# Own values carried to their queries by transfers, in a sparse-attention block on 8 cores

### What is the reference?

```python
mask[i, i] = True; mask[i, i - step] = True for step in 1, 2, 4, ... while i - step >= 0
h = layernorm(x) * (1 + ca) + sa
q, k, v = (h @ W_qkv + b_qkv)             # 16 heads of 16
attn = softmax(where(mask, q k^T * 16**-0.5, -inf))
x = x + ga * ((attn @ v) @ W_proj + b_proj)
h = layernorm(x) * (1 + cb) + sb
x = x + gb * (base(h) + shared(h) + top2_experts(h))
```

### What does the change do?

The own values of each half are copied seven times by DMA inside SBUF, each time SHIFT[k] partitions up, into a cleared buffer for half 0 and into buffers of weights that are no longer needed for half 1. Each copy is cut into a part whose row count is a multiple of 16 and a rest, which makes 22 transfers; a transfer moves 2 KB per partition. The near products then read the copies at the query's own partition, so `shift_probs` is gone (30 matmuls), `attend` transposes with the identity, and five clock-holding matmuls are dropped. The normalised near probabilities are written straight to PSUM by a separate multiplication after that of the far ones. The scores of half 0 run in one stretch, ahead of the value projection that stood among them; several neighbouring pieces of the order on TensorE, GpSimd and ScalarE are moved with it. VectorE clears half of the partitions of the first copy buffer at the start.

```diff
--- before.py
+++ after.py
@@ -109,10 +109,11 @@
         keys_back = sb("keys_back", [P, HALVES, BACK_SLOTS * P])
         vals = sb("vals", [P, SLOTS * D])
         prod = [[sb(f"prod{h}_{k}", [P, HALVES * PW]) for k in range(ND)] for h in range(PARTS)]
+        vshift0 = sb("vshift0", [P, NV - 1, PT * D])
         scoresT = [sb(f"scoresT{h}", [P, 512]) for h in range(PARTS)]
         probs = [sb(f"probs{h}", [P, ND, PH]) for h in range(PARTS)]
         smax = [sb(f"smax{h}", [P, 3, PH]) for h in range(PARTS)]
-        ssum = [sb(f"ssum{h}", [P, 2, PH]) for h in range(PARTS)]
+        ssum = [sb(f"ssum{h}", [P, 1, PH]) for h in range(PARTS)]
         xb = xs[:, BACK_SLOTS:SLOTS, :]
 
         def per_piece(name, shape):
@@ -169,6 +170,10 @@
         gates = sb("gates", [P, 2, D])
 
 
+        vshift1 = ([wqkv_sb[:, :, :].rearrange("p k n -> p (k n)")[:, n * PT * D:(n + 1) * PT * D] for n in range(3)]
+                   + [wmod_sb[:, k, :] for k in range(HALVES)]
+                   + [wmodT_sb[:, n * PT:(n + 1) * PT, :].rearrange("p c n -> p (c n)") for n in range(2)])
+        vshift = [[vshift0[:, n, :] for n in range(NV - 1)], vshift1]
         pS = [bank(f"pS{h}") for h in range(PARTS)]
         pQ = ctx.enter_context(nc.psum_tensor("pQ", [P, HALVES, 512], F32))
         pO = [pQ[:, h, :] for h in range(PARTS)]
@@ -207,7 +212,8 @@
         qkv_done, qkp_done, scores_full, scoresT_done, stok_full = (sem(n) for n in (
             "qkv_done", "qkp_done", "scores_full", "scoresT_done", "stok_full"))
         ssub_done, exp_done, probs_done = (sem(n) for n in ("ssub_done", "exp_done", "probs_done"))
-        shifted, queries_done = sem("shifted"), sem("queries_done")
+        spread_done, queries_done, clear_done = sem("spread_done"), sem("queries_done"), sem("clear_done")
+        moved = [[sem(f"moved{h}_{k}") for k in range(1, NV)] for h in range(PARTS)]
         pvv_done, pvp_done, presum_done, attn_full, attnT_done = (sem(n) for n in (
             "pvv_done", "pvp_done", "presum_done", "attn_full", "attnT_done"))
         y_full, x1_done, h2_full, h2T_done, down_full = (sem(n) for n in (
@@ -244,6 +250,11 @@
 
             slot = BACK_SLOTS + h * PT - (DIST[k] if k >= NV else 0)
             return vals[:, slot * D:(slot + PT) * D].rearrange("p (a d) -> p a d", d=DH)
+
+        def moves(shift):
+
+            whole = (P - shift) // 16 * 16
+            return [(0, whole)] + ([(whole, P - shift - whole)] if whole < P - shift else [])
 
         def key_fills(h, k):
 
@@ -300,6 +311,24 @@
                              (rb_sb[:, :], rb.rearrange("(a n) -> a n", a=1).broadcast_to([P, E])),
                              (lower_sb[:, :, :], lower)):
                 sp.dma_start(dst, src).then_inc(ld_ffn, 16)
+
+            def move_values(h):
+                sp.wait_ge(val_read, VALS.index((OWNG, h)) + 1)
+                if h == 0:
+                    sp.wait_ge(clear_done, 1)
+                else:
+                    sp.wait_ge(whi_done, len(SPLIT))
+                    sp.wait_ge(wlo_done, len(SPLIT))
+                    sp.wait_ge(mod_full, 1)
+                    sp.wait_ge(mcols_done, 2 * HALVES)
+                own = vals[:, (BACK_SLOTS + h * PT) * D:(BACK_SLOTS + (h + 1) * PT) * D]
+                for k in range(1, NV):
+                    for first, rows in moves(SHIFT[k]):
+                        sp.dma_start(vshift[h][k - 1][first + SHIFT[k]:first + SHIFT[k] + rows, :],
+                                     own[first:first + rows, :]).then_inc(moved[h][k - 1], 16)
+
+            move_values(0)
+            move_values(1)
             for i, (h, t, n) in enumerate(PIECES):
                 sp.wait_ge(out_done, i + 1)
                 sp.dma_start(out_v[:, h * PT + t:h * PT + t + n, :], out_sb[i][:, :, :]).then_inc(stored, 16)
@@ -409,20 +438,18 @@
             own_norm(2)
             weights_rest(SPLIT[2])
             other_norm(3)
-            for h, k in QK_P[:-2]:
+            for h, k in QK_P:
                 qk_product(h, k)
             gate_columns()
-            for h, k in QK_P[-2:]:
-                qk_product(h, k)
             pool.wait_ge(gates_done, 1)
             pool.wait_ge(ld_scaled, 64)
             gated_bias()
             residual_bias(0)
-            scale(wproj_sb[:, :, :], HALVES, 0)
-            residual_bias(1)
             pv_products(0, PV_P[:3])
             presum(0)
             pv_products(0, PV_P[3:])
+            scale(wproj_sb[:, :, :], HALVES, 0)
+            residual_bias(1)
             pv_products(1, PV_P[:3])
             presum(1)
             pv_products(1, PV_P[3:])
@@ -558,12 +585,12 @@
             hT_whole(0, 1)
             values_out(2, 1)
             keys_out(0)
+            scores_out(0)
             values_out(1, 1)
-            scores_out(0)
             gates_out()
-            values_out(1, 0)
             exponentials(0)
             scores_out(1)
+            values_out(1, 0)
             exponentials(1)
             values_out(0, 0)
             values_out(0, 1)
@@ -692,24 +719,26 @@
                     .then_inc(dve_step, 1)
                 dve.wait_ge(dve_step, steps[0])
                 steps[0] += 1
-                v.reciprocal(ssum[h][:, 1, :], ssum[h][:, 0, :]).then_inc(dve_step, 1)
+                share = pS[h][:, 512 - PH:512]
+                v.reciprocal(share, ssum[h][:, 0, :]).then_inc(dve_step, 1)
                 dve.wait_ge(dve_step, steps[0])
-                v.tensor_tensor(probs[h][:, :, :], probs[h][:, :, :],
-                                ssum[h][:, 1, :].unsqueeze(1).broadcast_to([P, ND, PH]), ALU.mult)\
-                    .then_inc(probs_done, 1)
+                v.tensor_tensor(probs[h][:, NV:ND, :], probs[h][:, NV:ND, :],
+                                share.unsqueeze(1).broadcast_to([P, NP, PH]), ALU.mult).then_inc(probs_done, 1)
+                v.tensor_tensor(pK[h][:, 0:NV * PH].rearrange("p (o g) -> p o g", o=NV), probs[h][:, 0:NV, :],
+                                share.unsqueeze(1).broadcast_to([P, NV, PH]), ALU.mult).then_inc(spread_done, 1)
 
             def pv_products(h, ks):
                 for k in ks:
-                    if h == 0 and k == 0:
-                        dve.wait_ge(probs_done, 1)
-                        dve.wait_ge(val_read, value_fills(0, 0))
-                        pr = probs[0][:, 0, :]
+                    dve.wait_ge(spread_done, h + 1)
+                    if k == 0:
+                        dve.wait_ge(val_read, value_fills(h, 0))
+                        near = values_at(h, 0)
                     else:
-                        dve.wait_ge(shifted, h + 1)
-                        dve.wait_ge(val_read, value_fills(h, 0))
-                        pr = pK[h][:, k * PH:(k + 1) * PH]
+                        dve.wait_ge(moved[h][k - 1], 16 * len(moves(SHIFT[k])))
+                        near = vshift[h][k - 1].rearrange("p (a d) -> p a d", d=DH)
+                    pr = pK[h][:, k * PH:(k + 1) * PH]
                     v.tensor_tensor(prod[h][k][:, :].rearrange("p (a d) -> p a d", d=DH),
-                                    pr.unsqueeze(2).broadcast_to([P, PH, DH]), values_at(h, k), ALU.mult)\
+                                    pr.unsqueeze(2).broadcast_to([P, PH, DH]), near, ALU.mult)\
                         .then_inc(pvv_done, 1)
 
             def residual(i):
@@ -797,6 +826,7 @@
                                 x1[i][:, :, :], ALU.add).then_inc(out_done, 1)
 
             v.memset(warm_sb[:, :], 0.0).then_inc(warm_set, 1)
+            v.memset(vshift0[0:SHIFT[NV - 1], :, :], 0.0).then_inc(clear_done, 1)
             stats_slots(0)
             negated_means(0)
             stats_slots(1)
@@ -823,9 +853,9 @@
             qk_products(1, 0, NV)
             softmax_front(0)
             softmax_back(0)
-            pv_products(0, PV_V[:1])
+            pv_products(0, PV_V[:2])
             softmax_front(1)
-            pv_products(0, PV_V[1:4])
+            pv_products(0, PV_V[2:4])
             softmax_back(1)
             pv_products(0, PV_V[4:])
             pv_products(1, PV_V)
@@ -1019,15 +1049,6 @@
                     ins = t_.transpose(pS[h][:, n * P:(n + 1) * P], scoresT[h][:, n * P:(n + 1) * P], ident)
                 ins.then_inc(stok_full, 1)
 
-            def shift_probs(h):
-
-
-                pe.wait_ge(probs_done, h + 1)
-                for k in range(1 - h, NV):
-                    ins = t_.matmul(pK[h][:, k * PH:(k + 1) * PH], circ_sb[:, SHIFT[k]:SHIFT[k] + P],
-                                    probs[h][:, k, :], start=True, stop=True)
-                ins.then_inc(shifted, 1)
-
             def attend(i, ks):
 
                 h, first, n = PIECES[i]
@@ -1041,13 +1062,11 @@
                         pe.wait_ge(pvv_done, NV * h + PV_V.index(k) + 1)
                     else:
                         pe.wait_ge(pvp_done, NP * h + PV_P.index(k) + 1)
-                    shift = SHIFT[k] if k < NV else 0
```

(26 more changed lines are left out.)

### What did one profiled run look like?

How to read it: one execution, slowest core, us unless ns; L and a number is a source line. 1 busy time by engine, 2 the same in 40 slices (tenths; PEclk the granted TensorE clock), 3 DMA queues, 4 the chain that set the end, 5 groups by cost and what they waited for, 6 DMA issues and landing times.

```text
span 74.3 us, 1378 instructions; the slowest of 8 cores (73.6 to 74.3 us)
## 1 busy us (share of the span) xinstructions
PE 67.4 (91%) x485; PEld 52.6 (71%) x485; DVE 54.6 (74%) x157; ACT 30.5 (41%) x59; POOL 43.4 (58%) x61
## 2 busy tenths in 40 slices
PE   3999697998779999999999999999999998999930
PEld 1333394885768895566965999889979995798710
DVE  1085305995558999999277999999997948989640
ACT  0615038908999994603642235000120335272200
POOL 6028006769449999989199799799990503400000
PEclk9999999999999999999999999999999999999999
DMA  0977999999442000000000000000000000000043
GB/s 4 241 162 200 303 249 336 264 312 296 144 109 30 15 4 0 0 0 0 0 9 0 0 0 0 13 0 0 0 0 0 0 0 4 0 0 13 0 184 99
DMA packets 5258, 5.56 MB, mean 75 GB/s; under 512 B 1145, under 2 KB 4610, under 8 KB 5250
## 3 DMA queue, kind: packets, MB, share of 16 engines
q1 hardware_dynamic: 4962, 5.46, 25.6%
q10 hardware_dynamic: 288, 0.00, 0.2%
HBM read 4.93 MB, written 0.52 MB: 73 GB/s over the span
## 4 chain that ended last, share of the span: by engine, by line
PE 68%; DMA 9%; ACT 9%; DVE 4%; issue 3%; POOL 2%; SPq 1%; ACTq 0%; POOLq 0%
PE pQ L1049 10%; DMA wmod_sb<-in_wmod 9%; PE pA L984 8%; PE pA L938 8%; PE pS L1011 8%; PE pS L1027 4%; PE pA L1061 4%; PE pQ L1092 4%; PE pA L1049 3%; ACT xhat L449 2%; PE pS L870 2%; ACT hT_hi L458 2%; PE pS L984 2%; PE pQ L1105 2%; DVE bn L597 2%
## 5 line engine op out<-in xcount | busy, mean ns | idle before, releaser
L385 POOL TENSOR_TENSOR prod<-probs,vals 128x512 f32<-128x512 f32 x8 | 8.8, 1123 | 1.0 <-DVE probs L697 1.0
L711 DVE TENSOR_TENSOR prod<-pS,vals 128x512 f32<-128x512 f32 x15 | 9.2, 680 | 0.2 <-PE pS L1027 0.2
L669 DVE TENSOR_TENSOR prod<-pQ,keys_own 128x512 f32<-128x512 f32 x14 | 8.6, 681 | 0.0
L1049 PE MATMUL pQ<-circ_sb,prod 128*128 128x128 f32 x66 | 7.9, 273 | 0.0
L860 PE MATMUL pS<-warm_sb 128*128 128x512 bf16 x18 | 6.8, 559 | 1.2 <-DVE warm_sb L799 1.2
L1049 PEld LDWEIGHTS pQ<-circ_sb,prod 128*128 128x128 f32 x66 | 7.4, 142 | 0.1
L323 POOL TENSOR_TENSOR vareps<-mv,lnc 128x2 f32<-128x2 f32 (+2 forms) x7 | 1.5, 218 | 9.7 <-DVE mv L600 9.7
L368 POOL TENSOR_TENSOR prod<-queriesT,keys_back 128x512 f32<-128x512 f32 (+1 forms) x6 | 7.0, 1195 | 0.0
L368 POOL TENSOR_TENSOR prod<-queriesT,keys_own 128x512 f32<-128x512 f32 (+1 forms) x5 | 5.8, 1177 | 2.0 <-ACT queriesT L442 2.0
L360 POOL TENSOR_TENSOR wqkv_lo<-wqkv_sb,wqkv_hi 128x512 fp32r<-128x512 f32 x3 | 3.9, 1287 | 4.9 <-ACT wqkv_hi L472 4.9
L597 DVE BATCH_NORM_STATS2 bn<-xs 128x6 f32<-128x256 f32 x12 | 4.3, 414 | 2.7 <-DMA xs<-in_x 2.7
(11 more groups left out here) (152 smaller groups left out, 167.0 us busy)
## 6 DMA issues: line engine op xcount, KB each, us to landing
xs<-in_x SPq DMA_DIRECT2D x2, 512.0 KB, 9.7
wmodT_sb<-in_wmodT SPq DMA_DIRECT2D x1, 1024.0 KB, 12.8
wqkv_sb<-in_wqkv SPq DMA_DIRECT2D x3, 256.0 KB, 7.8
xs<-in_x SPq DMA_DIRECT2D x2, 256.0 KB, 3.3
wmod_sb<-in_wmod SPq DMA_DIRECT2D x2, 256.0 KB, 7.0
wproj_sb<-in_wproj SPq DMA_DIRECT2D x1, 256.0 KB
wbase_sb<-in_wbase SPq DMA_DIRECT2D x1, 256.0 KB
out<-xhat SPq DMA_DIRECT2D x1, 256.0 KB, 2.1
```

Of the source, the lines that this page charges most:

```text
L385: g_.tensor_tensor(prod[h][k][:, :].rearrange("p (a d) -> p a d", d=DH), probs[h][:, k, :].unsqueeze(2).broadcast_to([P, PH, DH]), values_ ...
L669: v.tensor_tensor(prod[h][k][:, :].rearrange("p (a t) -> p a t", a=HALVES), pQ[:, :, h * PW:(h + 1) * PW], keys, ALU.mult).then_inc(qkv_do ...
L711: v.tensor_tensor(prod[h][k][:, :].rearrange("p (a d) -> p a d", d=DH), pr.unsqueeze(2).broadcast_to([P, PH, DH]), values_at(h, k), ALU.mult)\
L1049: ins = t_.matmul(pW[i][:, (m * n + t) * P:(m * n + t + 1) * P], prod[h][k][:, at:at + P], place, start=(k == PV_ORDER[h][0] and t == 0 an ...
```

### How fast was the old version?

| | |
|---|---|
| time, median of 3 runs | 75.88 us (75.54 to 76.17) |
| the profiled execution's own time | 75.98 us |
| its span on the slowest core | 74.3 us (all cores 73.6 to 74.3) |
| TensorE matmul busy | 67.4 us, 91% |
| VectorE busy | 54.6 us, 74% |
| GpSimd busy | 43.4 us, 58% |
| ScalarE busy | 30.5 us, 41% |
| chain that ended last, by engine | TensorE 68%, DMA 9%, ScalarE 9%, VectorE 4% |

### Faster or slower?

Change in run time: -4.5%.

The changed kernel takes 72.33 us (median of 4 runs, 72.11 to 72.68), the kernel before 75.72 us (4 runs). The ratio is 0.9548, with a 95% interval of 0.9488 to 0.9608: 3.4 us or 4.5% faster. In some executions, whatever the kernel, the cores of one die or of both ran at a granted clock of about 0.85 and took longer; these are left out of all times, here and in the experiments.

What follows compares the result with a forecast made beforehand. The prediction took VectorE to bound the kernel up to the first residual once TensorE's work was cut. Its terms, 1.4 + 0.5 - 0.3 + 0.5 = 2.1 us gained, gave 73.8 us, range 72.8 to 75.4 us.

Steps and rivals of the forecast that it cites:

- VectorE alone decides: From 37 to 56 us: with TensorE's work cut, VectorE's remaining products and softmax, ahead of the first residual, set the gain.
- TensorE's loss: On TensorE's chain: 16 shift matmuls of half 1 (1.70 us) and five clock-holding ones (1.08 us) go, 2.8 us.
- The scores of half 0 in one stretch: VectorE before the softmax of half 0: nearly all of its 1.60 us wait for transposed scores comes back, 1.4 us.
- The normalisation split in two: VectorE's normalisation in each half: the split costs about 0.15 us per half, 0.3 us in all.
- The two waits of 0.17 us (for the shift) and 0.40 us (for the projection): VectorE's waits for the shift and the first projection: both go, a gain of 0.5 us.
- The tail: After the first residual, 1.6 us earlier: most of half 1 is summed, so second projections stop pushing the tail, 0.5 us gained.
- The counter-case, a falling clock: TensorE, 46 to 54 us: idling drops its clock to 1.2 GHz, tail matmuls double, some 77.5 us; slower by over 1%: 0.10.
- The transfers and the clearing: Copies of the own values find idle queues and land well before their products; the clearing fills an idle start; no cost added.

### Why was the prediction right in direction and too small?

**The main cause.** The kernel is faster because TensorE lost 4.34 us of work from a chain without gaps (in the kernel before it was busy for all of the 36 us from 25 to 61 us): 30 matmuls that shifted probabilities (1.56 us for half 0, 1.70 us for half 1) and five that only held the clock (1.08 us). A new wait of 0.67 us for ScalarE took a part back, so that TensorE went from its first score matmuls to the first projection in 19.96 instead of 23.72 us. At that point the two engines meet: VectorE's first residual, the addition of the attention's result to the input, needs TensorE's projection and stands behind VectorE's own last product. VectorE's way to it became shorter by 3.72 us at the same time. With 4.33 us of matmuls that nothing reads put back at about the same places, the changed kernel took 76.64 us (a single execution) against 75.96 to 76.54 us of the kernel before. With the new order and the reciprocals in PSUM, but with the shifts and without the transfers, the kernel took a median of 77.1 us against 76.5 us, and VectorE waited 3.48 us for TensorE. So VectorE's part brings nothing while TensorE keeps its work. The reverse, less work on TensorE with nothing gained on VectorE, was not run. With VectorE's first residual 1.5 us later, the changed kernel still took only 72.8 to 73.0 us (reciprocals back in SBUF) and 73.3 to 73.6 us (the old order of the scores), against 75.5 to 76.2 us of the kernel before beside them.

**The limit: VectorE alone decides.** The prediction put TensorE's loss at 2.8 us (16 shift matmuls and the five clock-holding ones), named the like shift of half 0 and did not add it; that was 1.56 us more. It then let VectorE's first residual, forecast 1.6 us earlier, decide. That omission did not enter the sum, but with VectorE's part forecast rightly the 2.8 us would have been the limit, and too low a one. TensorE's projection and VectorE's last product now end within 0.2 us of each other. VectorE is tight: with the old order of the first scores back, its first residual came 1.5 us later and the time was 73.32 and 73.55 us. But TensorE is as tight: with the five clock-holding matmuls put back, its stretch up to the first projection grew by their full 1.08 us, and VectorE waited 0.93 us for the projection.

**The scores of half 0 in one stretch: 1.4 us forecast, 1.72 us measured** (softmax of half 0 at 35.53 instead of 37.25 us). VectorE's wait of 1.60 us for the transposed scores went whole.

**The normalisation split in two: forecast to cost 0.3 us over the two halves, in fact it gave 1.24 us.** This is the step that failed, a miss of 1.5 us in a sum of 2.1 us. I counted one more instruction and did not ask why a multiplication of 384 elements took 1.15 and 1.34 us when products of 512 elements took 0.68 us beside it. The trace of the kernel before had the answer: the multiplication had two inputs in SBUF, GpSimd was at work on SBUF, and it ended 0.41 and 0.42 us after GpSimd's instruction each time. The change moved one input, the reciprocals, to PSUM, and the parts took 0.29 and 0.42 us. It was not the split: in the kernel before, the single multiplication of half 1 took 0.55 us with the reciprocals in PSUM. With the reciprocals alone back in SBUF the two parts took 0.69 and 1.50 us in half 1, again ending behind GpSimd's instructions, and the first residual came 1.5 us later.

The Trainium skill, page "SBUF — State Buffer", section "Who interferes with whom", states this rule: a VectorE instruction with two SBUF inputs and a GpSimd instruction that reads SBUF need the same port, and the one that comes second blocks for the whole of the other; with at most one SBUF input, and outside VectorE's two-port modes, there is no contention. The traces agree: with the near probabilities in SBUF, so that each near product had two SBUF inputs, a product took 1.54 us (median of the largest group) beside GpSimd and 0.68 us once GpSimd was done.

**The two waits of 0.17 us (for the shift) and 0.40 us (for the projection)** went, as forecast (0.5 us). With them VectorE's first residual came 1.72 + 1.24 + 0.57 = 3.53 us earlier by these terms, and 3.72 us earlier in the trace; the other 0.19 us are not assigned.

**The tail: 0.5 us more forecast, 0.17 us less measured.** The forecast was that TensorE would by then have summed most of half 1, so that its second projections no longer push the tail. It had not: between its first and its second projection stood the same 38 summing matmuls as before, 5.95 us in both kernels (50.31 to 56.26 us, and 54.11 to 60.06 us). The last result's first instruction on VectorE began at 67.31 instead of 70.86 us, 3.55 us earlier. What held the tail was the second norm of half 0: its start moved from 59.41 to 56.52 us, by only 2.89 us, and TensorE's transposes of it began at 57.32 us, just behind its end at 57.25 us. GpSimd was now late with its scaling of weights and began the norm's first step at 55.23 us, over a microsecond after the statistics were ready (54.14 us).

Some of the forecast's closeness is luck: up to the residual it was too small by 2.1 us, and in the tail too large by 0.7 us.

**The counter-case, a falling clock, did not come.** The fear was that TensorE idles between products from 46 to 54 us without its clock-holding matmuls and falls to 1.2 GHz. The granted clock was 1.00 from 46 to 56 us on the profiled core, and TensorE was busy for all of those 10 us: it still had the end of a value projection and 34 summing matmuls ahead of its first projection, and more sums behind it. The price of 77.5 us put on this case is borne out by no run.

**The transfers and the clearing cost nothing**, as forecast. No product waited for a copy. VectorE's clearing of 3.04 us moved the first statistics from 3.87 to 4.84 us, and at 29.6 us VectorE was level with the kernel before again (29.55 against 29.59 us).

### What carries over to other kernels?

When two engines run side by side without slack, add up what each of them loses, and compare where they meet (here the first residual): the smaller sum limits the gain up to there. Here VectorE's gain was worth nothing without TensorE's, and a VectorE that was 1.5 us late cost 0.5 to 1.1 us. An instruction that takes much longer than others of its size in the same trace may hide a wait; set its end beside the ends of the other engines' instructions before carrying its duration into a sum. Where GpSimd works on SBUF all the time, give each VectorE instruction of two tensors one input in PSUM, even a small one such as a row of reciprocals.

### What was not expected of the hardware?

A blocked VectorE instruction shows no idle time before it: the wait is inside its duration (1.15 and 1.34 us for the multiplication of the kernel before), and the profile's column of waits stays empty. In the changed kernel this is seen once more, where VectorE's sums of the modulation (two SBUF inputs) meet GpSimd's scaling of weights. VectorE and GpSimd, timeline of the changed kernel:

```profile
53.13 1.28 POOL L372 TENSOR_TENSOR wbase_sb<-wbase_sb,gates 128x512 f32<-128x512 f32 x1
...
54.05 0.63 DVE L682 SCALAR_TENSOR_TENSOR wmodT_sb<-wmodT_sb,row_sb 128x256 f32<-128x256 f32 x1
54.36 0.91 POOL L457 TENSOR_TENSOR wup_sb<-wup_sb,gates 113x256 f32<-113x256 f32 x1
...
54.62 0.94 DVE L682 SCALAR_TENSOR_TENSOR wmodT_sb<-wmodT_sb,row_sb 128x256 f32<-128x256 f32 x1
```

The two other sums of this line that follow took 0.41 us each. The first here ends 0.27 us after one GpSimd instruction, the second 0.29 us after the next. GpSimd pays too: its instruction of line 457 took 0.91 us, and 0.72 us in the kernel before. That is part of why a residual that was 3.72 us earlier did not make the end as much earlier. With the reciprocals put back in SBUF, where the residual came later, GpSimd had finished by then, the sums took 0.39 to 0.42 us each, and the 1.5 us that VectorE was late shrank to 0.66 us at the second norm (57.18 against 56.52 us).

The seven shifted copies of half 0, cut into 11 transfers, were issued in 8.73 us while VectorE's score products ran, and these kept their 0.68 us; no slowing of VectorE by the transfers is seen.
